# A fused graph-attention layer: TensorE step order, LayerNorm and Gelu without Sqrt and Gelu tables, and GpSimd masks as int32 products

## The diff under test

- TensorE's order in a step: masks of block 0, two row units, scores of block 0, masks of block 1, scores of block 1, two row units, value weighing, fills. Before: masks of both blocks, scores of both, two row units, value weighing, the ScalarE fill, two row units, the VectorE fill.
- While attention steps run, Gelu is made as h * (0.5 + 0.5 tanh(h * (c + c' h^2))): ScalarE does Identity, Square and, two steps later, Tanh for each of 4 chunks (128x512); GpSimd does the rest, four operations a chunk. The single Gelu over 128x2048 goes. In the last pass, without attention steps, Gelu_apprx_tanh stays.
- LayerNorm 2's 1/sqrt is a bit guess on VectorE and three Newton steps on GpSimd (12 operations on 128x4) in place of a reciprocal and ScalarE's Sqrt; its statistics and its application are spread over steps 7, 8, 10 and 11.
- GpSimd masks by one product with a 0/1 mask in int32, on the bits of the float, where it had a bound (L496) and a float product (L502); and it takes 32 of the 128 blocks of a tile in place of 28.
- Several fills move: up projections from steps 13 to 19 to steps 15 to 21, down projections from 23 and 25 to 27 and 29, the first queries from 24 and 27 to 28 and 31.

```diff
-ACT_FILLS = {11: ("h2t", 0), 12: ("h2t", 1), 24: ("q", 0), 27: ("q", 1), 33: ("q", 2), 40: ("q", 3)}
-ACT_FILLS.update({13 + 2 * f: ("up", f) for f in range(FC)})
+UP_STEPS = [15 + 2 * f for f in range(FC)]
+ACT_FILLS = {12: ("h2t", 0), 13: ("h2t", 1), 28: ("q", 0), 31: ("q", 1), 34: ("q", 2), 40: ("q", 3)}
+ACT_FILLS.update({g: ("up", f) for f, g in enumerate(UP_STEPS)})
 for _p in range(1, PAIRS + 1):
     ACT_FILLS.update({QUARTER * _p - 12: ("shift", _p % PAIRS, 0), QUARTER * _p - 2: ("shift", _p % PAIRS, 1)})
-DVE_FILLS = {4: ("sums", PAIRS - 1), 5: ("back", PAIRS - 1), 7: ("proj",), 23: ("down", 0), 25: ("down", 1)}
+DVE_FILLS = {4: ("sums", PAIRS - 1), 5: ("back", PAIRS - 1), 7: ("proj",), 27: ("down", 0), 29: ("down", 1)}
...
+X_STEP = 2
 PROJ_STEP = 7
-SQRT_STEP = 9
+AGGR_STEP = 8
 APPLY_STEP = 10
-GELU_STEP = 21
-STORE_STEP = 26
+STORE_STEP = 30
...
+KEPT = [m for m in range(MB) if m % 4 == 3]
+
+
 def pool_masked(p, m):
-    return m % 4 == 3 and not (p == 2 and m % 8 == 7)
+    return m in KEPT
...
-        keep = sb("keep", [128, MB // 4, TILE], BF16)
+        keep = sb("keep", [128, len(KEPT), TILE], I32)
...
+        bent = [q_x[:, :], rows2[:, :, :].rearrange("p s d -> p (s d)")]
+        newton = sb("newton", [128, SUB], F32)
+        half_bits = sb("half_bits", [128, SUB], I32)
...
-                    nc.gpsimd.tensor_scalar(keep[:, m // 4, :], mask_t[:, m, :], 1.0 / BIG, 1.0, ALU.mult, ALU.add)\
+                    nc.gpsimd.tensor_scalar(keep[:, KEPT.index(m), :], mask_t[:, m, :], 1.0 / BIG, 1.0, ALU.mult, ALU.add)\
                       .then_inc(keep_done, 1)
-                n = i * NP + pool_before(g)
                 pool.wait_ge(score_taken, made(SCORES, i, bcd, SCORE_PLACE[g, 1]))
-                flat = probs[:, (2 * g + 1) % SLOTS, :]
+                if p == 0:
+                    pool.wait_ge(keep_done, i * len(KEPT) + (KEPT.index(m) + 1))
+
+                view = probs[:, (2 * g + 1) % SLOTS, :].bitcast(I32).rearrange("p (a n) -> p a n", a=2)
                 settled(pool)
-                nc.gpsimd.tensor_scalar(flat, flat, 128.0, 0.0, ALU.min, ALU.max).then_inc(probs_bounded, 1)
-                view = flat.rearrange("p (a n) -> p a n", a=2)
-                if p == 0:
-                    pool.wait_ge(keep_done, i * (MB // 4) + (m // 4 + 1))
-                pool.wait_ge(probs_bounded, n + 1)
+                nc.gpsimd.tensor_tensor(view, view, keep[:, KEPT.index(m), :].unsqueeze(1).broadcast_to([128, 2, TILE]),
+                                        ALU.mult).then_inc(probs_masked, 1)
+
+            def bend(i, bcd, f):
+
+                n = (i - 1) * FC + f
+                pool.wait_ge(score_taken, made(SCORES, i, bcd, ACT_PLACE[UP_STEPS[f]]))
+                z = bent[f % 2]
                 settled(pool)
-                nc.gpsimd.tensor_tensor(view, view, keep[:, m // 4, :].unsqueeze(1).broadcast_to([128, 2, TILE]),
-                                        ALU.mult).then_inc(probs_masked, 1)
+                nc.gpsimd.tensor_scalar(z, z, GELU_CUBE * GELU_SLOPE, GELU_SLOPE, ALU.mult, ALU.add).then_inc(bent_done, 1)
+                pool.wait_ge(bent_done, 2 * n + 1)
+                settled(pool)
+                nc.gpsimd.tensor_tensor(z, z, hidden[:, f, :], ALU.mult).then_inc(bent_done, 1)
+
+            def gate(i, f):
+
+                n = (i - 1) * FC + f
+                pool.wait_ge(tanh_done, n + 1)
+                z = bent[f % 2]
+                settled(pool)
+                nc.gpsimd.tensor_scalar(z, z, 0.5, 0.5, ALU.mult, ALU.add).then_inc(gate_half, 1)
+                pool.wait_ge(gate_half, n + 1)
+                settled(pool)
+                nc.gpsimd.tensor_tensor(hidden[:, f, :], z, hidden[:, f, :], ALU.mult).then_inc(gelu_done, 1)
+
+            def root2(i):
+
+                first = (i - 1) * ROOT_OPS
+                pool.wait_ge(ln2_step, (i - 1) * LN2_STEPS + LN2_STATS)
+                settled(pool)
+                for k in range(NEWTON):
+                    if k > 0:
+                        pool.wait_ge(root_step, first + 4 * k)
+                        settled(pool)
+                    nc.gpsimd.tensor_tensor(newton[:, :], rstd[:, :], rstd[:, :], ALU.mult).then_inc(root_step, 1)
+                    pool.wait_ge(root_step, first + 4 * k + 1)
+                    settled(pool)
+                    nc.gpsimd.tensor_tensor(newton[:, :], newton[:, :], inv_var[:, :], ALU.mult).then_inc(root_step, 1)
+                    pool.wait_ge(root_step, first + 4 * k + 2)
+                    settled(pool)
+                    nc.gpsimd.tensor_scalar(newton[:, :], newton[:, :], -0.5, 1.5, ALU.mult, ALU.add).then_inc(root_step, 1)
+                    pool.wait_ge(root_step, first + 4 * k + 3)
+                    settled(pool)
+                    nc.gpsimd.tensor_tensor(rstd[:, :], rstd[:, :], newton[:, :], ALU.mult).then_inc(root_step, 1)
             def body(i, par, b, c, d):
                 bcd = b, c, d
                 for g in range(STEPS):
+                    if d and g == AGGR_STEP:
+                        root2(i)
+                    if d and c and g - 1 in UP_STEPS:
+                        bend(i, bcd, UP_STEPS.index(g - 1))
+                    if d and c and g - 3 in UP_STEPS:
+                        gate(i, UP_STEPS.index(g - 3))
...
+                    if what[1] == 0 and bcd[2]:
+                        act.wait_ge(gelu_done, i * FC)
                     if not (isinstance(i, int) and i == 0 and what[1] == 0):
                         act.wait_ge(q_done, n)
                     nc.scalar.activation(q_neg[:, :], bank, ACT.Identity, scale=part_coef[:, 0:1])
                 elif what[0] == "h2t":
                     nc.scalar.activation(h2T[:, 256 * what[1]:256 * (what[1] + 1)], bank[:, 0:256], ACT.Identity,
                                          scale=gb[:, 2:3], bias=gb[:, 3:4]).then_inc(score_taken, 1)
+                elif what[0] == "up" and bcd[1]:
+                    f = what[1]
+                    n = (i - 1) * FC + f
+                    if f == 0:
+                        act.wait_ge(q_done, i * PAIRS)
+                    if f >= 2:
+                        act.wait_ge(gelu_done, n - 1)
+                    nc.scalar.activation(hidden[:, f, :], bank, ACT.Identity, bias=b1_col[:, f:f + 1])
+                    nc.scalar.activation(bent[f % 2], bank, ACT.Square, bias=b1_col[:, f:f + 1])\
+                      .then_inc(score_taken, 1)
                 elif what[0] == "up":
-                    nc.scalar.activation(hidden[:, what[1], :], bank, ACT.Identity if bcd[1] else ACT.Gelu_apprx_tanh,
+                    nc.scalar.activation(hidden[:, what[1], :], bank, ACT.Gelu_apprx_tanh,
...
-                    if d and c and g == GELU_STEP:
-                        nc.scalar.activation(hidden[:, :, :].rearrange("p f n -> p (f n)"),
-                                             hidden[:, :, :].rearrange("p f n -> p (f n)"),
-                                             ACT.Gelu_apprx_tanh).then_inc(gelu_done, 1)
-                    if d and g == SQRT_STEP:
-                        act.wait_ge(ln2_step, (i - 1) * LN_STEPS + LN_STATS)
-                        nc.scalar.activation(rstd[:, :], inv_var[:, :], ACT.Sqrt).then_inc(rstd_done, 1)
+                    if d and c and g - 2 in UP_STEPS:
+                        f = UP_STEPS.index(g - 2)
+                        act.wait_ge(bent_done, 2 * ((i - 1) * FC + f) + 2)
+                        nc.scalar.activation(bent[f % 2], bent[f % 2], ACT.Tanh).then_inc(tanh_done, 1)
...
-                    layer_norm_stats(lambda k: dve.wait_ge(ln2_step, (i - 1) * LN_STEPS + k), ln2_step, x_res)
+                    for s in range(SUB):
+                        nc.vector.bn_stats(stats[:, s, :], x_res[:, s, :]).then_inc(ln2_step, 1)
...
-                    if d and g == APPLY_STEP:
-                        dve.wait_ge(rstd_done, TILES + i)
-                        layer_norm_apply(ln2_step, x_res, rows2)
+                    if d and g == AGGR_STEP:
+                        before = (i - 1) * LN2_STEPS
+                        dve.wait_ge(ln2_step, before + SUB)
+                        for s in range(SUB):
+                            nc.vector.bn_aggr(mean_var[:, s, :], stats[:, s, :]).then_inc(ln2_step, 1)
+                        dve.wait_ge(ln2_step, before + 2 * SUB)
+                        nc.vector.tensor_scalar(inv_var[:, :], mean_var[:, :, 1], EPS, None, ALU.add).then_inc(ln2_step, 1)
+                        dve.wait_ge(ln2_step, before + 2 * SUB + 1)
+                        nc.vector.tensor_scalar(half_bits[:, :], inv_var[:, :].bitcast(I32), 1, None,
+                                                ALU.logical_shift_right).then_inc(ln2_step, 1)
+                        dve.wait_ge(ln2_step, before + 2 * SUB + 2)
+                        nc.vector.tensor_scalar(rstd[:, :].bitcast(I32), half_bits[:, :], -1.0, ROOT_GUESS,
```

(52 more changed lines are left out.)

## What the kernel has to compute

```python
qkv = layer_norm(x, g1, be1) @ w_qkv
scores = jnp.einsum('nhd,mhd->hnm', q, k) * SCALE
scores = jnp.where((adj != 0)[None, :, :], scores, -jnp.inf)
attn = jax.nn.softmax(scores, axis=-1)
out = jnp.einsum('hnm,mhd->nhd', attn, v).reshape(n, DIM)
x = x + out @ w_proj + b_proj
h2 = layer_norm(x, g2, be2)
return x + jax.nn.gelu(h2 @ w1 + b1, approximate=True) @ w2 + b2
```

## Where the time went without the edit

| | before |
|---|---|
| median of 3 runs, us | 1943.15 (1942.3 to 1944.14) |
| profiled execution, us | 1946.16 |
| its span, us | 1944.4 |
| mean granted TensorE clock | 0.959 |
| TensorE (PE) busy | 1701.3 us, 87% |
| VectorE (DVE) busy | 1456.3 us, 75% |
| ScalarE (ACT) busy | 1321.2 us, 68% |
| GpSimd (POOL) busy | 1128.1 us, 58% |
| chain that ended last | PE 44%, ACT 26%, issue 21%, DVE 8% |

### One profiled run, no edit

One profiled execution on the slowest core, in us unless ns is written; L12 is line 12 of the kernel. 1 busy time (PEld: TensorE's weight loads), 2 busy tenths in 40 slices (PEclk: granted clock), 3 DMA queues, 4 the chain that ended last, 5 costly groups with the idle time before them and its releaser, 6 DMA issues.

```text
span 1944.4 us, 48355 instructions
## 1 busy us (share of the span) xinstructions
PE 1701.3 (87%) x18018; PEld 542.2 (28%) x18018; DVE 1456.3 (75%) x4495; ACT 1321.2 (68%) x1431; POOL 1128.1 (58%) x1058
## 2 busy tenths in 40 slices
PE   6988898889998889888998889888898889888876
PEld 3422222232232322322222322323223322223224
DVE  6888888768887588867887688876887678876601
ACT  4547777667767677676776677676776677766671
POOL 5945676437754476546764477545765477543340
PEclk9869999999999899999999999999999999999996
DMA  7700135002530034101440034200450024400000
GB/s 209 168 16 2 46 120 110 2 7 87 116 72 2 17 105 111 48 1 61 123 97 2 7 94 116 66 2 28 125 114 15 1 73 116 70 1 7 2 7 6
DMA packets 168705, 115.20 MB, mean 59 GB/s; under 512 B 139283, under 2 KB 149014, under 8 KB 168470
## 3 DMA queue, kind: packets, MB, share of 16 engines
q1 hardware_dynamic: 157718, 103.71, 21.8%
q10 hardware_dynamic: 10752, 8.39, 1.4%
HBM read 74.33 MB, written 4.19 MB: 40 GB/s over the span
## 4 chain that ended last, share of the span: by engine, by line
PE 44%; ACT 26%; issue 21%; DVE 8%; DMA 1%; ACTq 1%; SPq 0%; POOLq 0%; POOL 0%; DVEq 0%
ACT probs L639 21%; PE score_ps L1023 11%; PE score_ps L1010 8%; PE pv_ps L918 6%; PE ring_ps L853 5%; DVE masked_out L677 5%; PE ring_ps L974 2%; PE score_ps L941 2%; PE ring_ps L957 2%; PE ring_ps L951 2%; PE ring_ps L964 2%; PE score_ps L931 2%; ACT q_stack L535 1%; ACT hidden L604 1%; PE score_ps L877 1%
## 5 line engine op out<-in xcount | busy, mean ns | idle before, releaser
L677 DVE CUSTOM_DVE_ANT_0 masked_out<-ring_ps,row_mask 128x512 bf16<-128x512 f32 x2048 | 1328.2, 689 | 307.8 <-PE ring_ps L853 250.8
L639 ACT ACTIVATE probs<-score_ps,score_scale 128x1024 f32<-128x1024 f32 x1024 | 1084.6, 1110 | 501.6 <-PE score_ps L1023 488.3
L918 PE MATMUL pv_ps<-probs,v_ones 128*17 128x512 f32 x4096 | 552.0, 612 | 2.9 <-POOL probs L502 2.9
L496 POOL TENSOR_SCALAR probs<-probs 128x1024 f32<-128x1024 f32 x224 | 232.9, 1040 | 481.6 <-ACT probs L639 478.3
L502 POOL TENSOR_TENSOR probs<-probs,keep 128x1024 f32<-128x1024 f32 x224 | 478.2, 2135 | 40.7 <-POOL probs L496 28.9
L853 PE MATMUL ring_ps<-k_stack,q_stack 51*64 51x512 f16 x4096 | 455.6, 400 | 33.5 <-DVE row_max L677 33.1
L1010 PE MATMUL score_ps<-mask_t,ident_bf 64*64 64x512 bf16 x3200 | 331.9, 393 | 98.1 <-ACT probs L639 77.4
L1023 PE MATMUL score_ps<-q_stack,k_stack 51*64 51x512 f16 x4096 | 346.3, 396 | 66.1 <-ACT probs L639 37.8
L853 PEld LDWEIGHTS ring_ps<-k_stack,q_stack 51*64 51x64 f16 x4096 | 149.0, 106 | 481.9 <-DVE row_max L677 400.0
L1023 PEld LDWEIGHTS score_ps<-q_stack,k_stack 51*64 51x64 f16 x4096 | 103.6, 105 | 265.5 <-ACT probs L639 98.9
L677 DVE DVE_READ_ACCUMULATOR2_ANT row_max<- 128x1 f32 x2048 | 170.3, 83 | 0.0
(11 more groups left out here) (92 smaller groups left out, 894.5 us busy)
## 6 DMA issues: line engine op xcount, KB each, us to landing
adj_in<-adj SPq DMA_DIRECT2D x128, 512.0 KB, 4.1
xnT_dram<-attn ACTq DMA_DIRECT2D x8, 256.0 KB, 3.6
mask_t<-row_mask SPq DMA_TRANSPOSE x128, 3.4
xq<-xnT_dram ACTq DMA_DIRECT2D x8, 256.0 KB, 2.7
x_res<-x ACTq DMA_DIRECT2D x8, 256.0 KB, 3.6
out<-rows ACTq DMA_DIRECT2D x8, 256.0 KB, 2.3
w_sb<-L_gnn_w SPq DMA_DIRECT2D x2, 256.0 KB
probs<-x SPq DMA_DIRECT2D x1, 256.0 KB, 2.9
```

The costliest lines, as they stand in the source:

```text
L496: nc.gpsimd.tensor_scalar(flat, flat, 128.0, 0.0, ALU.min, ALU.max).then_inc(probs_bounded, 1)
L639: nc.scalar.activation(probs[:, (2 * g + n) % SLOTS, :], score_ps[:, half:half + 2, :].rearrange("p a n -> p (a n)"), ACT.Exp, scale=score ...
L677: nc.vector.tensor_tensor_reduce(out=masked_out[:, place % 3, :], in0=ring_ps[:, place % 3, :], in1=row_mask[:, j, ch * 512:(ch + 1) * 512 ...
L918: last = nc.tensor.matmul(pv_ps[32 * k:32 * k + HD + 1, :], v_ones[:, BLOCKS * (g % QUARTER) + b, 2 * p + a, :], probs[:, (2 * g + b) % SL ...
```

## A guess before measuring

Bound: handing round of score banks between TensorE and the exponential, plus two stalls. 10 - 3 + 5 + 1 = 13 us a tile, over about seven tiles some 90 us, slightly discounted: 1858 us, range 1815 to 1915.

## Timing with the edit

The kernel now needs 1.7% less time.

| | before | after |
|---|---|---|
| median, us | 1943.64 | 1910.34 (1908.57 to 1914.82, 4 runs) |
| ratio, 95% interval | | 0.9828 (0.9813 to 0.9842) |
| profiled execution, us | 1946.16 | 1914.82 |
| its span, us | 1944.4 | 1913.0 |
| mean granted TensorE clock | 0.959 | 0.966 |

The kernel is 1.7% faster: 33 us where 85 were forecast. The before column's median is that of its four runs beside the changed kernel.

A forecast was written before the change was run, and what follows sets the result against it.

The forecast's parts named there:

- two terms of 5 us: Per tile: 5 us from the stall at the Sqrt going, and 5 us from scores ahead of block 1's masks.
- this stall: At the Gelu: table loads and work leave TensorE idle 2.25 us, then slow matmuls; 5 us a tile to gain.
- the eight added activations: On ScalarE in place of the Gelu: 0.69 us each in four busy steps, 5.5 us, 3 counted as time.
- the second stall: At LayerNorm 2: Sqrt with its loads ends in TensorE's idle 2.57 us, then slow matmuls; 5 us a tile to gain.
- The 6 us of slow matmuls: After each stall the same matmuls take about twice as long for some 6 us, costing about 3 us more.
- the order: Block 0's scores ahead of block 1's masks shrink the exponential's 1.04 us average wait; 5 us a tile.
- The small term: Sixteen mask matmuls fewer a tile give 1.7 us of TensorE, about 1 us on the path.
- The way to slower: Tanh forces its own table, or the int32 product is much dearer: 5 us a tile more, about 1980 us; slower 0.08.

## Looking back

### Why the prediction was right in direction and wrong in size

The forecast was 1858 us, 85 us of gain; the kernel took 1910.34 us, 33 us of gain. The range (1815 to 1915) held it near its upper end, and by its width: of the 13 us a tile that the prediction added up, 10 stood on two terms of 5 us that did not come.

The main cause of the gain is the Gelu. Before, ScalarE left the exponentials once a tile for a table load (1.28 us), a Gelu over 128x2048 (1.91 us) and a load back (1.28 us); TensorE ran dry for 2 to 3 us and then ran at half clock for 3.4 to 6.8 us in most tiles. With the single Gelu put back into the changed kernel, alone, it took 1929.93 us against 1910.34: 20 of the 33 us (17 by the ratios to the kernel before), in seven tiles 2.8 us each. The prediction had 5 us for this stall less 3 us for the eight added activations, 2 us a tile. That was about right: with Tanh the steps at the Gelu are 4.4 us shorter and the up projections 1.7 us longer.

The step that failed most is the second stall. The prediction read TensorE's idle 2.57 us behind the Sqrt as made by the Sqrt and its table loads, and counted 5 us a tile for their going. They went, and the four steps around LayerNorm 2 grew from 16.9 to 17.4 us. The idle time belonged in good part to VectorE: an apply of the LayerNorm on 128x128, 0.34 us alone, took 2.06 us beside GpSimd's product, and ended when the product did. In the changed kernel the Newton root put GpSimd's product of step 7 on top of the applies again (2.38 us in five of seven tiles), with TensorE idle 1.86 us and then at half clock for more than 6 us. Two runs show it. With the Sqrt kept and only the product held back until the applies were done, the kernel before took 1930.16 us against 1946.37, 9 of these 16 us in the four steps at LayerNorm 2. With the root moved behind one product and another product held back, the changed kernel took 1897.18 us against 1910.34, nearly all of it in those four steps. The term's size was off too: in the tiles of that last run in which the clock stayed up the four steps took 13.9 us, so 3 us a tile was to be had there and not 5. The 6 us of slow matmuls counted behind the Sqrt were those of one tile; in the other six the lower clock lasted 3.4 us. The row that told whose wait it was stood at hand: the timeline's idle time named VectorE's maximum as what ended it, and not ScalarE.

The second step that failed is the order: the prediction took the exponential's wait for scores, 1.04 us on average, as time that an earlier score would give back, 5 us a tile, until VectorE's maxima and TensorE bind. That bound left no room. With the old order put back alone the kernel took 1908.13 us, no slower, although the exponentials then waited 485.7 us in place of 452.6. Plain steps took 2.69 and 2.91 us with the old order and 2.88 with the new. The mechanism itself was right, as the end of the last tile shows, where there are no row scores to make and VectorE is idle: a plain step there took 2.49 us with the new order and 2.80 us with the old. So with the old order the row scores don't hold a step; the order itself does, as the prediction said, at 2.80 us. With the new order the row scores and their maxima hold it at 2.88 us. By the trace, what binds among those is the ring of three banks between TensorE and VectorE, which the new order closes through value weighing; this last is argued, not tested.

The small term, 1 us a tile for sixteen mask matmuls, was of the right size: with four blocks given back to TensorE the kernel took 1916.03 us, 5.7 us more (0.7 us a tile), though the intervals overlap. By the traces, the same matmuls cost 1.8 us a tile with TensorE's old order (52.7 us for steps 32 to 47 in the kernel before, 50.9 with the old order put back and the matmuls left out). So the 1.7 us a tile that steps 32 to 47 lost can be had by leaving them out alone, and the new order adds nothing to it (51.0 us).

The mean tile went from 225.3 to 221.4 us: 2.8 us at the up projections and the Gelu, 1.7 us in steps 32 to 47, less 0.6 us at LayerNorm 2, and the rest level, since the step at the tile's end (3.68 us before, 2.91 or less with either the new order or the later residual load) is paid for by the longer plain steps. The last tile is 8.0 us shorter, 5.8 of them from the new order in steps that mostly have no row scores. The last pass, which has no attention steps to hide it, is 2 us longer (52.3 against 50.3 us from the last exponential's start to the end). At LayerNorm 2 the Newton root's twelve operations take 4.4 us where the Sqrt with its loads took 2.8. The way to slower that the prediction named did not come about: no table is loaded for Tanh, and the int32 product takes 2.36 us against 3.18 us for the float pair.

### What to carry to other kernels

When an engine's idle time stands next to a suspicious instruction, look at what the profile says ended it and at how long that releaser's own instructions took against their shortest: an apply of 2.06 us whose fellows take 0.34 us is the finding, and the Sqrt beside it is not. A wait summed over a whole kernel is not a gain until it is known that nothing else holds the step; change the order alone and time it before counting on it. A stretch of the same kernel in which the suspected holder is absent can tell as much as a run: the last tile's steps without row scores took 2.49 us where the others took 2.88. A function that takes ScalarE to another table is not priced by its loads alone: here loads and work took 4.5 us, TensorE ran dry 2.97 us behind them and then ran at half clock, and the steps around grew by 4.4 us.

### What the runs showed of the hardware

- A `tensor_scalar` of VectorE on 128x128 float32, from SBUF to SBUF, waits a GpSimd product out: 0.34 us alone, 2.06 us (float product of 2.13 us) and 2.38 us (int32 product of 2.40 us) beside one, ending within 0.1 us of it. VectorE's masked maxima, which read PSUM and SBUF, took 0.69 us beside the same products.
- An int32 product of 128x1024 on GpSimd took 2.36 us, the float32 product 2.14 us, a two-step `tensor_scalar` of the same size 1.04 us.
- A table load took 1.28 us and started in the moment in which the exponential before it ended (1306.91 after one that began at 1304.78 and took 2.12).
- The granted clock went to 0.50 behind idle times of TensorE of 1.86 and 2.97 us and was back after 3.4 or 6.8 us. Behind an idle time of 1.67 us in one and the same step it went to 0.50 in two of the changed kernel's seven tiles, and in four of seven where the apply was kept clear of the product; in the others it stayed at 1.00.
